# Two more quantizer tiles under the attention, and products and squares in halves

**Trace summary.** The page is one execution under the profiler, slowest core; times in us unless marked ns, Lnnn a source line. Parts: engine busy times, 40 slices in busy tenths (PEclk is TensorE's granted clock), DMA queues, the critical chain, the costliest instruction groups (busy, mean ns, idle before and its releaser), DMA issues.

```text
span 2964.1 us, 46598 instructions; the slowest of 8 cores (2954.9 to 2964.1 us)
## 1 busy us (share of the span) xinstructions
PE 2596.1 (88%) x16919; PEld 1285.2 (43%) x17096; DVE 1660.0 (56%) x1934; ACT 1449.0 (49%) x1846; POOL 359.3 (12%) x242
## 2 busy tenths in 40 slices
PE   2987777777779979988999879999999888999998
PEld 2444444444434444434444534444444443444444
DVE  7878998999976873885347344212216534321223
ACT  5689899999922212221258864201106874410110
POOL 0001223223231220221100000100000000100000
PEclk9998788888899999999999999999999999999999
DMA  7331348668789553443731103613443012621434
GB/s 195 58 84 44 89 105 174 155 143 175 157 231 230 155 110 103 121 78 78 146 53 33 21 11 57 111 22 57 68 71 58 12 19 36 104 49 25 76 96 156
DMA packets 327085, 279.16 MB, mean 94 GB/s; under 512 B 257488, under 2 KB 274128, under 8 KB 324304
## 3 DMA queue, kind: packets, MB, share of 16 engines
q1 hardware_dynamic: 291872, 179.69, 25.8%
q0 software_dynamic: 34992, 96.48, 18.3%
HBM read 252.39 MB, written 42.47 MB: 99 GB/s over the span
## 4 chain that ended last, share of the span: by engine, by line
PE 55%; ACT 13%; DVE 13%; DVEq 7%; issue 5%; DMA 3%; SPq 2%; ACTq 1%; POOL 1%; POOLq 0%
PE psA L1879 19%; PE psB L1913 10%; ACT ARENA L806 6%; PE psA L1634 3%; PE psA L1156 3%; ACT ARENA L1785 3%; DMA ARENA<-QBUF 2%; PE psA L1647 2%; PE psA L576 2%; DVEq L356 2%; DVE QBUF L1287 1%; DVEq L392 1%; DVE QBUF L1284 1%; PE psB L1412 1%; PE psB L754 1%
## 5 line engine op out<-in xcount | busy, mean ns | idle before, releaser
L1879 PE MATMUL psA<-QBUF,ARENA 128*128 128x512 bf16 x2698 | 608.6, 384 | 22.3 <-DVE ARENA L2049 10.5
L806 ACT ACTIVATE ARENA<-psA 128x1024 bf16<-128x1024 f32 x544 | 530.9, 1036 | 37.7 <-PE psA L721 10.6
L1879 PEld LDWEIGHTS psA<-QBUF,ARENA 128*128 128x128 bf16 x2752 | 271.1, 99 | 356.2 <-issue 40.8
L1977 ACT ACTIVATE ARENA<-psA,B1GC 128x512 bf16<-128x512 f32 x168 | 115.2, 687 | 590.0 <-PE psA L1879 589.8
L2049 DVE SCALAR_TENSOR_TENSOR ARENA<-psA,B1AC,ARENA 128x512 bf16<-128x512 f32 (+1 forms) x176 | 132.1, 750 | 475.9 <-ACT ARENA L1977 467.2
L710 PE MATMUL psA<-ARENA 64*128 64x512 bf16 x896 | 205.0, 447 | 124.2 <-ACT ARENA L806 121.8
L1913 PE MATMUL psB<-ARENA 128*128 128x512 bf16 x1382 | 305.0, 379 | 1.4
L754 PE MATMUL psB<-ARENA 128*128 128x65 bf16 x4352 | 257.8, 208 | 13.4 <-DVE ARENA L833 12.7
L754 PEld LDWEIGHTS psB<-ARENA 128*128 128x128 bf16 x4352 | 200.5, 107 | 128.8 <-issue 124.0
L422 POOL TENSOR_TENSOR ARENA<-ARENA,QBUF 128x2048 bf16<-128x2048 bf16 (+1 forms) x42 | 151.5, 3608 | 573.8 <-DVE ARENA L393 573.8
L1913 PEld LDWEIGHTS psB<-ARENA 128*128 128x128 bf16 x1408 | 137.3, 98 | 163.5
(11 more groups left out here) (311 smaller groups left out, 3880.3 us busy)
## 6 DMA issues: line engine op xcount, KB each, us to landing
ARENA<-w POOLq DMA_DIRECT2D x94, 512.0 KB, 6.1
ARENA<-x_in SPq DMA_DIRECT2D x32, 512.0 KB, 10.4
x_s<-ARENA SPq DMA_DIRECT2D x32, 512.0 KB, 4.4
ARENA<-x_s SPq DMA_DIRECT2D x32, 512.0 KB, 5.3
QBUF<-wg SPq DMA_DIRECT2D x22, 512.0 KB, 4.6
QBUF<-wu SPq DMA_DIRECT2D x22, 512.0 KB, 4.6
ARENA<-wqgT_s POOLq DMA_DIRECT2D x10, 1024.0 KB, 7.1
ARENA<-wquT_s POOLq DMA_DIRECT2D x10, 1024.0 KB, 10.8
```

Of the source, the lines that this page charges most:

```text
L806: e.activation(k.U0[:, i % 4, :, :], k.psA[:, b:b + 2, :], AF.Exp).then_inc(s.ex, 1)
L1879: mm = t.matmul(k.psA[:, 2 * (st % 2) + ag, :], k.W1S[:, n % 4, ag, ic, :], k.XH[:, ic, c:c + 512], start=(ic == 0), stop=(ic == 7))
L1977: e.activation(k.GH[:, st % 2, :], k.psA[:, 2 * (st % 2) + 1, :], AF.Gelu, bias=k.B1GC[:, hc:hc + 1]).then_inc(s.ge, 1)
```

**Timings so far.**

| what | value |
|---|---|
| median of 3 runs | 3083.75 us (2958.77 to 3234.36) |
| profiled execution, its own time | 2965.64 us |
| span of the slowest core (of the others) | 2964.1 us (2954.9 to 2962.2) |
| TensorE busy | 2596.1 us, 88% of the span |
| VectorE busy | 1660.0 us, 56% |
| ScalarE busy | 1449.0 us, 49% |
| GpSimd busy | 359.3 us, 12% |

**Computes.**

```python
def fp4_quant_dequant(x):
    xb = x.reshape(shape[:-1] + (shape[-1] // BLOCK, BLOCK))
    scale = jnp.max(jnp.abs(xb), axis=-1, keepdims=True) / 6.0
    scale = jnp.maximum(scale, jnp.float32(1e-12))
    xn = xb / scale
    idx = jnp.searchsorted(_MID, jnp.abs(xn))
    q = _GRID[idx] * jnp.sign(xn) * scale
    return q.reshape(shape)
...
gate = fp4_linear(x, w_gate)
y = fp4_linear(x, w_up)
h = jax.nn.silu(gate) * y
return fp4_linear(h, w_down)
```

**Modification.** Three things are changed.

- `QPACE` asks for 80 steps instead of 78 at attention step 312, and for 164 instead of 156 at the end, which is 40 tiles instead of 38. The load of the last tile is queued with the others in `sp_q`; in `sp_wo` its line is then skipped.
- In the feed-forward, the VectorE product by the reciprocal and the ScalarE square are each made in two halves with a semaphore count for each, and the square stands behind the second Silu of the next group instead of the third.
- The rows of constants that the attention's operands need (`seed_rows`) are set by single memsets: those of QP in the statistics of token groups 1 and 2 of the layer norm, those of KP behind the tables of the projection. SyncE waits for each of them by itself.

```diff
--- before.py
+++ after.py
@@ -256,6 +256,8 @@
     v.wait_ge(s.x[g], 64 * (l + 1))
     for j in range(4 * g, 4 * g + 4):
         v.tensor_reduce(k.ssum[:, j:j + 1], k.XT[l][j], axis=AX.X, op=ALU.add)
+    if 1 <= g < 3:
+        seed_row(k, k.s_prj, k.QP, 64 * g - 32, 0.0)
     v.wait_ge(s.sq, NT * l + 4 * g + 4)
     v.drain()
     v.tensor_scalar(k.ssum[:, cols], k.ssum[:, cols], 1.0 / D, None, op0=ALU.mult)
@@ -279,9 +281,7 @@
 def dve_ln(k, s, l):
     for g in range(4):
         dve_ln_stat(k, s, l, g)
-        if g == 0:
-            seed_rows(k, k.s_prj, k.QP, 0.0)
-        else:
+        if g:
             dve_ln_norm(k, s, l, g - 1)
     dve_ln_norm(k, s, l, 3)
 
@@ -457,7 +457,8 @@
                 if c == 3:
                     sp_wo_load(k, 0)
                     sp_wo_load(k, 1)
-        sp_qload(k, q, n + 3)
+        if n + 3 < NQ:
+            sp_qload(k, q, n + 3)
         sp_qturn(k, q, n)
         if n:
             sp_qstore(k, q, n - 1)
@@ -612,9 +613,10 @@
 def dve_proj(k, s):
     v = k.ve
     v.wait_ge(k.s_ln.tp, NT)
-    seed_rows(k, s, k.KP, -1.0)
     v.memset(k.V0[:, :, :, 64:65], 1.0)
     dve_tables0(k, s)
+    for a in (32, 96):
+        seed_row(k, s, k.KP, a, -1.0)
     for a in range(40):
         n, tc = a // 4, a % 4
         cols = slice(512 * tc, 512 * tc + 512)
@@ -633,15 +635,13 @@
             v.tensor_reduce(k.KMX, k.KMT, axis=AX.X, op=ALU.max).then_inc(s.km, 1)
 
 
-def seed_rows(k, s, dst, value):
-    for a in (32, 96):
-        rows = k.ve.memset(dst[a:a + 32, 0, :], value)
-    rows.then_inc(s.seed, 1)
+def seed_row(k, s, dst, a, value):
+    k.ve.memset(dst[a:a + 32, 0, :], value).then_inc(s.seed, 1)
 
 
 def sp_rows(k, s, dst, n):
-    k.sy.wait_ge(s.seed, n)
-    for a in (32, 96):
+    for i, a in enumerate((32, 96)):
+        k.sy.wait_ge(s.seed, 2 * n - 1 + i)
         row = dst[a:a + 32, 0:1, :].broadcast_to((32, dst.shape[1] - 1, T))
         k.sy.dma_start(out=dst[a:a + 32, 1:, :], in_=row).then_inc(s.zr, 16)
 
@@ -860,7 +860,7 @@
 
 
 NS0 = UNIT_END[-1]
-QPACE = ((0, 0), (40, 3), (144, 28), (312, 78), (NS0, 156))
+QPACE = ((0, 0), (40, 3), (144, 28), (312, 80), (NS0, 164))
 
 
 def pace(u):
@@ -1028,6 +1028,8 @@
     for j in range(2, 6):
         sp_wo_load(k, j)
     for j in range(NT):
+        if j == 4 and quants(NS0) + 3 < NQ:
+            sp_qload(k, k.q, NQ - 1)
         sy.wait_ge(s.add, j + 1)
         sy.dma_start(out=k.x1r[:, j, :].rearrange("p (a b) -> p a b", a=4), in_=xwo(k, j)).then_inc(k.st[j // 2 % 4], 16)
         if j == 0:
@@ -1037,8 +1039,6 @@
             sp_wo_load(k, j + 5)
             sp_wo_load(k, j + 6)
         n = quants(NS0) + (j - 6) // 3
-        if j == 6:
-            sp_qload(k, k.q, NQ - 1)
         if j >= 6 and j % 3 == 0 and n < NQ:
             sp_qturn(k, k.q, n)
             sp_qstore(k, k.q, n - 1)
@@ -1212,10 +1212,12 @@
 def act_ffn_sq(k, s, g):
     e = k.se
     W = 4 * OCS[g % 12 // 2]
-    e.wait_ge(s.y, g + 1)
     if g:
         e.wait_ge(s.out, g)
-    e.activation(k.HS[:, 0:W], k.H[:, g % 2, 0:W], AF.Square).then_inc(s.sq, 1)
+    for i in range(2):
+        cols = slice(W // 2 * i, W // 2 * i + W // 2)
+        e.wait_ge(s.y, 2 * g + i + 1)
+        e.activation(k.HS[:, cols], k.H[:, g % 2, cols], AF.Square).then_inc(s.sq, 1)
 
 
 def act_x1_sq(k, s, j):
@@ -1257,7 +1259,7 @@
             if j4 == 0 and g >= 2:
                 e.wait_ge(s.qg, g - 1)
             e.activation(k.H[:, g % 2, w * j4:w * j4 + w], gu_pair(k, n)[:, 0, 0:w], AF.Silu).then_inc(s.si, 1)
-            if j4 == 2 and g % 12:
+            if j4 == 1 and g % 12:
                 act_ffn_sq(k, s, g - 1)
             if n == 51:
                 act_x1_inv(k, s, 1)
@@ -1281,9 +1283,11 @@
         v.reciprocal(r, t)
     elif part == 1:
         v.drain()
-        v.tensor_tensor(blocks(hb), blocks(hb), per_block(r, W), op=ALU.mult).then_inc(s.y, 1)
+        for i in range(2):
+            y, ri = hb[:, W // 2 * i:W // 2 * i + W // 2], r[:, W // 32 * i:W // 32 * i + W // 32]
+            v.tensor_tensor(blocks(y), blocks(y), per_block(ri, W // 2), op=ALU.mult).then_inc(s.y, 1)
     elif part == 2:
-        v.wait_ge(s.sq, g + 1)
+        v.wait_ge(s.sq, 2 * g + 2)
         v.scalar_tensor_tensor(hb, sq, QB0, hb, op0=ALU.add, op1=ALU.subtract)
     else:
         v.drain()
```

**Effect.** The kernel needs nearly the same time, 0.3% more.

The change made the kernel slightly slower: the ratio of its time to that of the kernel before is 1.003, with a 95% interval of 1.0016 to 1.0045, over 22 runs of each. The medians are 2972.56 us (2968.44 to 3279.78) and 2966.38 us (2958.77 to 3279.31); I had forecast 2962 us. The high ends are disturbed executions, which both kernels have and the ratio leaves out.

The account below looks back on a forecast made before the run. It took VectorE and ScalarE as both full under the first attention's last column. Sum: 2965.6 + 17 (attention) - 18 (projection) - 7 (start) + 4 (feed-forward) = about 2962 us, with 8 chances in 10 of 2940 to 3100.

Parts of the forecast that it names:

- 17 us lost under the attention: First attention, last column: VectorE and ScalarE both full, so two more quantizer tiles lengthen the attention by 17 us.
- 18 us won in the output projection: Output projection: a load stall of about 9 us and some 9 us of tile work go, 18 us less.
- 7 us won at the start: Start: four memsets of 1.50 and 1.76 us leave the chain and fall into idle time, 7 us less.
- 4 us lost in the feed-forward: First feed-forward: halved product and square overlap, but the third Silu stands behind the squares; 4 us more over both halves.
- the payback: Gains forecast against the longer attention: 18 us less in the output projection and 7 us less at the start.
- The 9 us of stall at the last tile's load: Output projection: stall of about 9 us at the late-issued load goes, as that load moves under the attention.
- The further 9 us from tile work between the additions: Output projection: the two moved tiles' work between the additions goes, some 9 us less.
- the 12.98 us of the load: Output projection: VectorE was said to wait 12.98 us for the last tile's load, issued late.
- the memsets of constant rows would fall into idle time: Start: memsets moved behind the reductions or the tables cost nothing there, 7 us less for the four.
- 1.3 us lost against 1 us won: First feed-forward chain: halves overlap by about 1 us; the third Silu and its product cost about 1.3 us.
- The rival that I named: Attention and projection: extra steps delay scores, squares block ScalarE, projection returns only 9 us; about 2985 us, no chance given.

**Why the prediction was wrong.**

**The direction.** I forecast a sum of 4 us less, from 17 us lost under the attention, 18 us won in the output projection, 7 us won at the start and 4 us lost in the feed-forward. The kernel became slower, by a ratio of 1.003 (1.0016 to 1.0045), 9 us or so. The step that failed is the payback: of the 18 us in the output projection 10.2 us came, and of the 7 us at the start none, but 2.3 us were lost. With the measured sizes the sum is 15.5 - 10.2 + 2.3 + 0.6 (the feed-forward with the halves alone) = 8.2 us more.

**The main cause** is the two quantizer tiles moved under the attention. They lengthen the attention by more than they shorten the projection. With all of the change but the new pace the kernel took 0.9979 (0.996 to 0.9998) of the time before; with the pace added, 1.003. Over 8 cores the median attention grew from 646.0 to 661.5 us, and the median projection shrank only from 77.5 to 67.3 us. With the new pace alone it was 661.7 and 67.8 us, and the time 1.0018 (0.998 to 1.0055), an interval that by itself also allows no loss.

**The attention: 17 us forecast, 15.5 us measured.** This term held. What it consists of I had not said. ScalarE's busy time rose by 5.1 us (606.5 to 611.6); the four squares of two tiles, at some 1.05 us each, are 4.2 of them. ScalarE's idle time rose by 9.9 us (39.7 to 49.6), and VectorE's busy time by 18.9 us (586.1 to 605.0). So a third is ScalarE's own work, and two thirds are idle time. Most of that has a name: a tile's square on ScalarE waits for VectorE's product, and the exponentials behind it in ScalarE's program wait with it. As medians over the cores this wait rose from 2.9 us (2.0 to 3.2) to 9.9 us (8.1 to 13.1), which is 7.0 of the 9.9 us. Under the last column (600 to 800 us) the kernel before has no such wait on core 0, and the kernel after has on core 1 (L415 is the square, L379 VectorE's product, L806 the exponential, L723 TensorE's scores; us in total, times, longest):

```profile
ACT ARENA L415 <- DVE QBUF L379: 6.4, 4, 2.1
ACT ARENA L806 <- PE psA L723: 3.0, 6, 0.5
```

With VectorE's steps on two tiles cut to 64 columns, 14.1 us of its busy time went, the squares' wait fell to 5.1 us (3.2 to 6.7), and ScalarE's idle time by 5.4 us; so VectorE's fullness is the cause of that wait. A slower TensorE is not: its granted clock over the attention fell too (0.84 to 0.82, medians), but the exponentials' waits for it rose only from 30.6 to 32.0 us. The rest, 1.5 us, is open.

**The projection: 18 us forecast, 10.2 us measured.** The 9 us of stall at the last tile's load went: TensorE was busy 0.69 us of the ten from 880 us and is busy 9.40 us. The further 9 us from tile work between the additions did not come. (I had called the 12.98 us of the load VectorE's wait. They are the load from issue to landing; VectorE was idle for 9.5 us of them, which is what the sum used.) I had counted VectorE's freed time as if nothing stood behind it. Two things did. TensorE itself is busy for 61.8 of the 77.5 us before, so at that speed no more than 16.0 us could be won; I could have read that bound. And the next in line are the residual rows: VectorE's waits for them rose from 7.0 to 20.6 us (medians; on core 4 from 5.8 to 20.7 us). Their loads are not slower: from issue to landing they took 8.8 us before and 8.4 us after (medians of the 14 that are issued in this stage). But a load may start only when its buffer is free, from the ninth tile of 128 tokens on when the store of an earlier sum has landed, and the additions now come sooner than that (13.3 of the 20.7 us on core 4 stand there). With these loads cut to a quarter they landed in 4.2 us, the projection took 62.1 us, TensorE's idle time in it fell from 7.8 to 3.6 us, and the wait was gone. The DMA engines were full in this stage before as well as after: their share was 0.85 to 1.17 in stretches of 10 us from 850 to 910 us (core 0, before) and 0.89 to 1.14 from 860 to 910 us (core 1, after). The Trainium skill's page "DMA: Bandwidth & Descriptors", section "Issuing engines are not separate DMA queues", says that transfers started by any engine run on the same 16 DMA engines and interleave; the traces agree as far as they go: with the residual loads cut to a quarter, the stores of the sums, of unchanged size, landed in 5.2 us instead of 9.2 us. Both are issued by SyncE, so no run here shows it for different issuing engines.

**The start: 7 us forecast, 2.3 us lost.** I said that the memsets of constant rows would fall into idle time. Those of the keys did not: they moved from ahead of the tables to between the last table and the first rotation, which is the same chain. The first matmul of the queries and keys comes 3.7 us earlier (82.5 to 78.8 us) and the last 2.4 us later (178.8 to 181.2 us). With the memsets alone moved, the first exponential comes 2.6 us later, so this loss is theirs; it moved the whole time by a ratio of 1.0002 (0.9978 to 1.0026). The traces show where time is lost and not merely kept. The memsets now stand where TensorE is already at work and waits for VectorE: with them alone moved it was idle for 5.1 us between 84 and 96 us, against 1.8 us before. The granted clock from 85 to 95 us was then 0.66 to 0.82, where it had been 1.00 on seven of the eight cores. VectorE's first rotation starts 1.1 us later than before, its ninth 2.7 us later (medians). No run separates the clock from the wait.

**The feed-forward: 4 us lost forecast, nothing measured.** For the single group the step held: I had 1.3 us lost against 1 us won, and from the product to the next pass it took 4.45 us and takes 4.71 us, since the Silu now stands behind the squares. Over all 24 groups it does not add up, as I had let it: the stretches sum to 106.5 us before and 106.1 us with the halves alone. Most groups grew by 0.25 us, but the third, the ninth and the twenty-first shrank by 1.2 to 1.8 us (medians of the cores); on core 0 the third went from 6.7 to 4.7 us, as its product had taken 4.58 us beside one of GpSimd. With the halves alone the stage took 439.3 us against 438.7 us, and the kernel 1.0009 (0.9985 to 1.0033). With the whole change the stage took 435.3 us, but 438.8 us in the kernel with smaller residual loads, whose feed-forward is the same; so the 3.4 us are no gain to count on.

**The rival that I named** said that each step under the attention delays the scores too, that the squares block ScalarE, and that the projection, bound by TensorE, gives back only the 9 us of the stall. It came nearer in kind. The projection gave back 10.2 us, though not as TensorE alone bound it, which was still idle for 7.8 us. The rival was put at 2985 us, which was too much: the squares do block ScalarE, but by 7.0 us more in total over the attention, in some 6 waits where there were 2.

**What stays open.** The three parts alone add up to 0.18 + 0.09 + 0.02 = 0.29%, the whole to 0.3%, but each interval of the three includes 1. From the marks, the loss at the end of the projection is 6.5 us, and at the last gate matmul 3.1 us, of one profiled execution; the timed difference of 9 us is larger. The pace's own price is as loose: the ratios with and without it are 0.5% apart, some 15 us, and the last gate matmuls 5.1 us. In the profiled execution the median core's span rose by 2.3 us (2959.1 to 2961.35) and the slowest core's by 5.8 us (2964.1 to 2969.9), so a part lies in the spread between the cores, and no run isolates that. The earlier load of the last tile, with the old pace, goes with a projection shorter by 2.6 us (77.4 us with the memsets alone, 74.8 us with all but the pace); no run has it alone, and the ratio of 0.9979 suggests more.

**What to carry to other kernels.**

Before filler work is moved under a stage, ask of both ends: at the new place, is any engine that it uses nearly full (here VectorE was busy 191 of 200 us, and the stage grew by 15.5 us for 18.9 us of work), and at the old place, what ends last once it is gone? There the gain is bounded by the idle time of the engine that does the stage's own work (16.0 us here), and the next wait in line, here the residual loads, takes a part of that. See too whether the late load can be cured by itself: queued two tiles earlier, with nothing added under the attention, the last tile's load held VectorE for 2.6 us instead of 9.6 us. And an instruction moved within one engine's program is only won when its new place has idle time, not just another name.

**What the runs showed of the hardware.**

A VectorE instruction can be held up for the length of a GpSimd one. In the kernel after, core 4, the small scale of 128x128 elements takes 1.62 us and ends with GpSimd's product (start us, us, line):

```profile
704.79 2.28 DVE L315 TENSOR_REDUCE QBUF<-QBUF 128x128 f32<-128x2048 f32 x1
707.15 1.62 DVE L358 TENSOR_SCALAR QBUF<-QBUF 128x128 f32<-128x128 f32 x1
```

```profile
705.02 3.67 POOL L422 TENSOR_TENSOR ARENA<-ARENA,QBUF 128x2048 bf16<-128x2048 bf16 x1 [9.97 <-DVE ARENA L393]
```

705.02 + 3.67 = 708.69 us, and 707.15 + 1.62 = 708.77 us. In the feed-forward, with no GpSimd product beside it, the same form of instruction takes 0.23 us (kernel before, core 0):

```profile
961.65 0.23 DVE L1279 TENSOR_SCALAR qbm<-qbm 128x128 f32<-128x128 f32 x1
```

The reduction beside the same product is not slowed (2.28 us). On core 4 of the kernel after, 26 of the 33 such scales between 190 and 850 us run beside a GpSimd product, most of them for 1.62 us; so about 1.4 us of most tiles there are this wait, and VectorE's busy time holds it as if it were work. With two tiles cut to 64 columns it is plainer still: a scale of 128x4 elements took 3.63 us beside a GpSimd product that ended at 708.33 us (core 4, 704.72 + 3.63 = 708.35 us). The Trainium skill's page "SBUF — State Buffer", section "Who interferes with whom", says that VectorE and GpSimd share one pair of ports under an exclusive lock, that a `tensor_scalar` can take it and that `tensor_reduce` on trn2 does not; both rows agree.
